# Context and first mask loaded in alternating halves, and the key projection's parts behind the first attention

## The chip, the cores and the metric

The kernel runs on all eight NeuronCores of one Trainium2 chip (two dies of four cores). Each core has the engines TensorE (PE, matrix products into the accumulator memory PSUM), VectorE (DVE), ScalarE (ACT), GpSimd (POOL) and SyncE (SP, which here issues every transfer). The engines run their own instruction streams and meet through semaphores. The metric is the device time in microseconds of the slowest core. The cores don't speak to each other: each computes 32 of the 128 output columns of one of the two batch items, and repeats everything ahead of the last layer.

## The reference

Six layers are added to `x` one after another (2 x 128 x 128, context 2 x 2048 x 128):

```python
x = x + L0_xattn(layernorm(x), ctx, ctx, mask_if1)        # one head, 2048 keys: the part that is changed
x = x + L0_attn(layernorm(x))                             # chunked recurrence with decay
x = x + L0_ffn(layernorm(x))                              # 8 experts, top 2
x = x + L1_xattn(layernorm(x), ctx, ctx, fside, mask_ik1) # 16 heads, 2048 keys
x = x + L1_attn(layernorm(x))                             # causal, one head
x = x + L1_ffn(layernorm(x))                              # 16 soft experts

def L0_xattn(query, key, value, mask):
    q, k, v = query @ Wq + bq, key @ Wk + bk, value @ Wv + bv
    scores = where(mask == 0, -1e9, q @ k.T / sqrt(128))
    return (softmax(scores) @ v) @ Wo + bo
```

## The kernel before, in words

Everything is written out by hand: one program for each engine, with a wait where another engine's result is needed. Nothing reorders it, so the order on an engine is the order of the source. `link` makes the engine wait for its own instruction, `step` only counts it.

**Start.** SP issues ten loads in one row: `start` (identity, x, small weights), the whole transposed context `ctx_t` (128 x 2048, signal `ctxt_in`), the first mask `mask0` (128 x 2048 integers, `mask0_in`, the first half of the tile `early`), `first` (the weights of the first products), the context by rows `ctx_r`, `second`, `slots`, `third`, `mask1` and `g_t`. In the meantime PE multiplies `ones` by `ones` (`keep_busy`, L948), with counts from the table `BUSY`: 8 while the loads come, 6 named "context".

**First attention, first half.** The queries are folded with the key weights into `t0` (DVE, L612). PE forms the scores of four quarters of 512 keys straight from the context (L969), one PSUM bank each. A product of 32-bit numbers is two PE instructions ("passes") in the trace, so four quarters are eight. The mask's row of quarter 0 is turned into numbers by DVE (L619), those of quarters 1 to 3 by ACT (L391). DVE adds each row to its quarter and keeps the running minimum (L625, four times), then works out the arguments of the exponential (L630 to L633). ACT exponentiates quarter by quarter (L413), with `first_part(0)` between the second and the third.

**First attention, second half.** PE transposes the four exponentiated quarters (`transpose_first`, L993); DVE copies quarters 0, 1 and 3 (`copy_p0`, L658), ACT quarter 2 (L416) into `p0_t`; PE weighs the context rows with them (`weigh_context`, L1003, sixteen products of two passes). DVE copies the sum to `t1` (L680), PE multiplies it by the folded output weights (L1020), DVE adds it to x (L684, the first new x). Its normalised form is at L589, after statistics (L574 to L576) and the inverse root on POOL (L329).

**The second attention's keys.** The same PSUM banks 0 to 3 then take the projected keys of `L1_xattn` (`project_keys`, L974, one call for each quarter of 512). Each half of 1024 keys is split into three bf16 parts: `first_part` (ACT, L397) rounds two banks to the first part, `without_first` (DVE, L645, once for each quarter) subtracts it, `second_part` (ACT, L401) rounds the rest, `third_part` (DVE, L652, each quarter) takes what is left. SP saves each part to DRAM as it comes (L268), in a fixed order: first parts, second parts, third part of half 0; it reloads half 0 by heads, saves the third part of half 1, and reloads that. The second attention's first scores (L1113) wait for these reloads. Banks 0 to 3 next take the projected values (`project_values`, L1034), each bank once `without_first` has read it.

Small jobs for the next layers stand between: ACT exponentiates the decay table (L421), copies folded weights (L424, L426), values (L405) and the recurrence's product (L429), and then the transposed rows (L433).

## Time and profile before

| | before |
|---|---|
| three runs | 152.21, 153.37 and 165.84 us, median 153.37 |
| profiled execution | time 152.73 us, span of the slowest core 149.8 us |
| spans of cores 0 to 7 | 149.8, 146.6, 147.9, 149.6, 149.1, 148.0, 148.7, 149.3 us |
| busy share of the span | PE 90%, PE's weight loads 62%, DVE 73%, ACT 62%, POOL 37% |
| loads ahead of the first attention | `start` 258 KB, context 1,024 KB, mask 1,024 KB, `first` 273 KB |

The span runs from the first to the last instruction of the slowest core; the time of the execution is some 3 us longer. In the rows, a time in brackets is how long the engine stood idle before the instruction, and who released it; where an instruction stands for a group, xN gives how many. The granted clock (PEclk) is the share of full speed that TensorE's clock had by the profiler's record; the rate at which its passes follow one another is read beside it.

### The profile page before, as it was taken

How to read it: one execution, taken by the hardware profiler on the slowest of the kernel's cores; microseconds unless marked ns; L12 is line 12 of the kernel's file. 1: busy time of each engine (PE TensorE's matmuls, PEld its weight loads, DVE VectorE, ACT ScalarE, POOL GpSimd, SP SyncE). 2: the span in 40 equal slices, each digit the busy share in tenths (PEclk: the TensorE clock that was granted, in tenths of full speed). 3: DMA queues.
4: the chain of work that ended last, by engine and by line, in shares of the span. 5: the costliest groups of instructions: out<-in, count | busy, mean ns of one | idle time of the engine just before them, and what ended most of it. 6: DMA issues, size and time to landing. Idle time of an engine off the chain costs nothing.

```text
span 149.8 us, 2904 instructions; the slowest of 8 cores (146.6 to 149.8 us)
## 1 busy us (share of the span) xinstructions
PE 134.8 (90%) x1086; PEld 92.8 (62%) x1086; DVE 109.8 (73%) x246; ACT 92.5 (62%) x156; POOL 55.1 (37%) x65
## 2 busy tenths in 40 slices
PE   7799998995986997999999999999986759999993
PEld 7693488663854755666666666657755548464652
DVE  0514786788487999999999999996632354989852
ACT  3805396669276779998989898989124204853440
POOL 5103200110109766766666666666951010000000
PEclk9999999999598699999999999999999996999999
DMA  6999999942246899999940000006980000000000
GB/s 123 214 305 331 298 338 341 371 152 64 71 130 152 175 154 198 199 230 426 362 201 0 0 7 0 2 4 175 210 179 0 0 0 0 0 0 4 2 0 4
DMA packets 5437, 20.31 MB, mean 136 GB/s; under 512 B 944, under 2 KB 1072, under 8 KB 4400
## 3 DMA queue, kind: packets, MB, share of 16 engines
q1 hardware_dynamic: 5424, 20.13, 49.4%
q8 instruction: 8, 0.13, 0.4%
q14 instruction: 5, 0.04, 0.1%
HBM read 18.54 MB, written 1.59 MB: 134 GB/s over the span
## 4 chain that ended last, share of the span: by engine, by line
PE 70%; DVE 12%; issue 9%; ACT 3%; DMA 2%; POOL 1%; POOLq 0%; DVEq 0%
PE ps L1132 19%; PE ps L1151 11%; PE ps L1113 5%; PE ps L1251 4%; DVE lg L778 4%; PE ps L969 3%; PE ps L1003 2%; PE ps L1228 2%; PE ps L974 2%; DMA start<-in_start 2%; PE ps L948 2%; PE ps L1260 2%; PE ps L1034 2%; PE ps L1271 2%; PE ps L1302 1%
## 5 line engine op out<-in xcount | busy, mean ns | idle before, releaser
L367 POOL TENSOR_TENSOR weighted<-pc,g_t 128x512 f32<-128x512 f32 x30 | 37.8, 1283 | 18.0 <-ACT pc L477 18.0
L778 DVE CUSTOM_DVE_ANT_0 lg<-ps,mask 128x2048 f32<-128x2048 f32 x16 | 36.6, 2288 | 2.3 <-PE ps L1113 1.9
L468 ACT ACTIVATE lg<-lg,cols 128x2048 f32<-128x2048 f32 x16 | 32.1, 2005 | 8.5 <-DVE cols L778 8.4
L1132 PE MATMUL ps<-start,lg 128*128 128x128 f32 x256 | 35.6, 284 | 0.9 <-ACT lg L468 0.9
L1132 PEld LDWEIGHTS ps<-start,lg 128*128 128x128 f32 x256 | 28.1, 144 | 13.2 <-issue 6.6
L788 DVE TENSOR_TENSOR weighted<-ps,g_t 128x512 f32<-128x512 f32 x34 | 21.7, 682 | 1.7 <-PE ps L1132 1.7
L1151 PE MATMUL ps<-weighted,v 128*32 128x256 f32 x256 | 16.7, 384 | 0.0
L329 POOL TENSOR_TENSOR rstd<-ve,minus_half 128x1 f32<-128x1 f32 x6 | 3.3, 555 | 34.5 <-DVE ve L576 34.5
L477 ACT ACTIVATE pc<-ps 128x512 f32<-128x512 f32 x30 | 16.0, 582 | 0.0
L948 PE MATMUL ps<-ones 128*128 128x128 f32 x66 | 12.8, 353 | 1.0 <-POOL ones L332 1.0
L948 PEld LDWEIGHTS ps<-ones 128*128 128x128 f32 x66 | 11.6, 261 | 1.7 <-POOL ones L332 1.0
L1113 PE MATMUL ps<-keys_space,queries 56*128 56x512 bf16 x64 | 9.9, 390 | 1.7 <-DVE cols L778 1.7
L1151 PEld LDWEIGHTS ps<-weighted,v 128*32 128x32 f32 x256 | 6.9, 109 | 5.4 <-issue 2.0
L543 ACT ACTIVATE weighted<-ps 128x256 f32<-128x256 f32 x8 | 3.1, 382 | 5.6 <-PE ps L1260 5.6
L1034 PE MATMUL ps<-second,context 128*128 128x128 f32 x32 | 6.0, 311 | 0.0
L521 ACT ACTIVATE lg<-ps,cols 128x128 f32<-128x128 f32 x4 | 1.4, 366 | 7.0 <-DVE cols L855 7.0
L1034 PEld LDWEIGHTS ps<-second,context 128*128 128x128 f32 x32 | 5.4, 231 | 0.5 <-issue 0.5
L413 ACT ACTIVATE lg<-lg,cols 128x512 f32<-128x512 f32 x4 | 3.2, 803 | 3.1 <-DVE cols L633 3.1
L1251 PE MATMUL ps<-context,lg 128*64 128x256 f32 x32 | 5.1, 395 | 0.0
L391 ACT ACTIVATE early<-early,cols 128x512 f32<-128x512 int32 x3 | 1.9, 712 | 5.0 <-DMA early<-in_mask 5.0
L969 PE MATMUL ps<-context,t 128*128 128x512 f32 x8 | 4.9, 774 | 0.0
L889 DVE SCALAR_TENSOR_TENSOR weighted<-ps,cols,keys_space 128x256 f32<-128x256 f32 x8 | 3.9, 484 | 1.4 <-PE ps L1251 1.1
(260 smaller groups left out, 218.4 us busy)
## 6 DMA issues: line engine op xcount, KB each, us to landing
early<-in_wu SPq DMA_DIRECT2D x1, 2048.0 KB, 15.0
context<-in_wg SPq DMA_DIRECT2D x1, 2048.0 KB, 20.5
keys_space<-in_bgu SPq DMA_DIRECT2D x2, 1024.0 KB, 10.9
keys_space<-k_dram SPq DMA_DIRECT2D x12, 160.0 KB
k_dram<-saved SPq DMA_DIRECT2D x6, 256.0 KB, 5.5
context<-in_ctx_t SPq DMA_DIRECT2D x1, 1024.0 KB, 7.8
early<-in_mask SPq DMA_DIRECT2D x1, 1024.0 KB, 10.6
context<-in_ctx_r SPq DMA_DIRECT2D x1, 1024.0 KB, 14.3
```

What stands on the lines that cost most here:

```text
L367: pool.tensor_tensor(weights[i // 2 % 2][:, 4 * q:4 * q + 4, i % 2, :], pc[:, n % COPIES, :].rearrange("p (c n) -> p c n", c=4), g_t[:, 4 ...
L468: act.activation(ring[i % 3], ring[i % 3], ACT.Exp, bias=mn[:, i % 3:i % 3 + 1], scale=-1.0, accum_out=den1[:, i:i + 1]).then_inc(s["exp_r ...
L477: act.activation(pc[:, n % COPIES, :], ps[:, BANK[i, q], :], ACT.Copy).then_inc(s["pt_copied"], 1)
L778: dve.tensor_tensor_reduce(ring[i % 3], ps[:, 0:4, :].rearrange("p a n -> p (a n)"), mask1[:, :], 1.0, FAR, ALU.add, ALU.min, mn[:, i % 3: ...
L788: dve.tensor_tensor(weights[i // 2 % 2][:, 4 * q:4 * q + 4, i % 2, :], ps[:, BANK[i, q], :].rearrange("p (c n) -> p c n", c=4), g_t[:, 4 * ...
L948: mm(ps[:, bank, 0:128], ones[:, :], ones[:, :], start=True, stop=True)
L969: mm(ps[:, q, :], t0[:, :], ctx_t[:, q * 512:(q + 1) * 512], start=True, stop=True).then_inc(s["s0_psum"], 1)
L1034: ins = mm(ps[:, t // 4, t % 4 * 128:t % 4 * 128 + 128], ctx_t[:, t * 128:(t + 1) * 128], w["wv1"], start=True, stop=True)
L1113: ins = mm(ps[:, 2 * tile + half, :], queries[rows, i, :], keys[rows, i, half * 512:(half + 1) * 512], start=True, stop=True)
L1132: ins = tp(ps[:, bank, n * 128:(n + 1) * 128], ring[i % 3][:, c * 128:(c + 1) * 128], ident)
L1151: ins = mm(ps[32 * j:32 * j + 32, VALUE_BANKS[g], 0:256], v[:, c, 32 * (i // 4):32 * (i // 4) + 32], weights[g % 2][:, c, :, :].rearrange( ...
L1251: ins = mm(ps[64 * j:64 * j + 64, bank + p % 2, 0:F1], slots_t[:, 2 * p + j, :], weight[:, 2 * p + j, :], start=True, stop=True)
```

## The change

Five edits belong together. The table `BUSY` has 1 for "context" instead of 6. SP loads context and mask in halves of 1024 columns, alternating, so it issues two loads more; PE waits for the half it needs, ACT turns the mask's rows 0, 1 and 3 into numbers, DVE row 2 between its second and third quarter. ACT's four exponentials stand in one row, and `first_part(0)` behind them; `first_part(1)` moves behind `second_part(0)` and the decay table, `second_part(1)` behind the recurrence's copy. PE's `project_keys(3)` moves behind the last context product. On DVE `without_first(2)` and `without_first(3)` move behind the first new x, and `third_part(0, 0)` ahead of it.

```diff
-BUSY = {"loads": 8, "context": 6, ...
+BUSY = {"loads": 8, "context": 1, ...
...
             sp.dma_start(start[:, :], a["start"]).then_inc(s["start_in"], 16)
-            sp.dma_start(ctx_t, a["ctx_t"]).then_inc(s["ctxt_in"], 16)
-            sp.dma_start(mask0.bitcast(I32), a["mask0"]).then_inc(s["mask0_in"], 16)
+            for half in range(2):
+                at = slice(half * HALF, (half + 1) * HALF)
+                sp.dma_start(ctx_t[:, at], a["ctx_t"][:, at]).then_inc(s[f"ctxt_in{half}"], 16)
+                sp.dma_start(mask0[:, at].bitcast(I32), a["mask0"][:, at]).then_inc(s[f"mask0_in{half}"], 16)
...
-            act.wait_ge(s["mask0_in"], 16)
-            for q in range(1, 4):
+            for q in (0, 1, 3):
+                act.wait_ge(s[f"mask0_in{q // 2}"], 16)
                 row = mask0[:, q * 512:(q + 1) * 512]
                 act.activation(row, row.bitcast(I32), ACT.Relu, scale=-MASKED, bias=wide_bias).then_inc(s["mask0_wide"], 1)
...
             for q in range(4):
-                if q == 2:
-                    first_part(0)
                 row = lg[:, 0, q * 512:(q + 1) * 512]
                 act.activation(row, row, ACT.Exp, bias=bias0, scale=nflag, accum_out=den0_parts[:, q:q + 1])\
                    .then_inc(s["s0_exp"], 1)
+            first_part(0)
             act.wait_ge(s["pt0_psum"], 3)
             act.activation(p0_t[:, 1024:1536], ps[:, P0_BANKS[2], :], ACT.Copy).then_inc(s["pt0_act"], 1)
-            first_part(1)
             second_part(0)
...
-            second_part(1)
+            first_part(1)
...
             act.activation(t0[:, :], ps[:, 7, 0:N], ACT.Copy).then_inc(s["v0_ready"], 1)
+            second_part(1)
...
-            dve.wait_ge(s["mask0_in"], 16)
-            link(dve.tensor_scalar(mask0[:, 0:512], mask0[:, 0:512].bitcast(I32), 0, MASKED, ALU.is_equal, ALU.mult))
             for q in range(4):
                 at = slice(q * 512, (q + 1) * 512)
-                if q:
-                    dve.wait_ge(s["mask0_wide"], q)
+                if q == 2:
+                    dve.wait_ge(s["mask0_in1"], 16)
+                    link(dve.tensor_scalar(mask0[:, at], mask0[:, at].bitcast(I32), 0, MASKED, ALU.is_equal, ALU.mult))
+                else:
+                    dve.wait_ge(s["mask0_wide"], (1, 2, None, 3)[q])
...
             step(dve.reciprocal(rinv0, den0))
-            without_first(2)
...
-            without_first(3)
+            third_part(0, 0)
...
-            normalise(x[1], 1)
+            normalise(x[1], 1, lambda: without_first(2))
...
             keep_transpose(1)
-            third_part(0, 0)
+            without_first(3)
...
-            pe.wait_ge(s["ctxt_in"], 16)
             for q in range(4):
+                pe.wait_ge(s[f"ctxt_in{q // 2}"], 16)
                 mm(ps[:, q, :], t0[:, :], ctx_t[:, q * 512:(q + 1) * 512], start=True, stop=True).then_inc(s["s0_psum"], 1)
...
-            project_keys(3)
             pe.wait_ge(s["ctxr_in"], 16)
...
             weigh_context(3)
+            project_keys(3)
```

The lines of the changed kernel stand up to two lower: L969 is L970, L1020 is L1021, L684 is L685, L589 is L590.

On PE, from the dummy products named "context" to the second context product, before (rows print one product, so a pair of passes, and x6 stands for six products; `ps` is PSUM, L969 the scores, L974 the key projection, L993 the transposes, L1003 the context products):

```order
L948 MATMUL ps<-ones 128x128 x6
L969 MATMUL ps<-context,t 128x512 [waits ctxt_in,qp_ready]
L969 MATMUL ps<-context,t 128x512 x3
L974 MATMUL ps<-context,first 128x512 [waits s0_masked,first_in]
L974 MATMUL ps<-context,first 128x512 [waits s0_masked]
L980 MATMUL ps<-first 128x128 [waits fold_src]
L981 MATMUL ps<-wob,ones 128x128
L974 MATMUL ps<-context,first 128x512 [waits s0_masked]
L993 MATMUL ps<-start,lg 128x128 [waits s0_exp]
L993 MATMUL ps<-start,lg 128x128 x3
L974 MATMUL ps<-context,first 128x512 [waits s0_masked]
L1003 MATMUL ps<-weighted,context 128x128 [waits pt0_ready,ctxr_in]
```

and of the change:

```order
L949 MATMUL ps<-ones 128x128
L970 MATMUL ps<-context,t 128x512 [waits ctxt_in0,qp_ready]
L970 MATMUL ps<-context,t 128x512 [waits ctxt_in0]
L970 MATMUL ps<-context,t 128x512 [waits ctxt_in1] x2
L975 MATMUL ps<-context,first 128x512 [waits s0_masked,first_in]
L975 MATMUL ps<-context,first 128x512 [waits s0_masked]
L981 MATMUL ps<-first 128x128 [waits fold_src]
L982 MATMUL ps<-wob,ones 128x128
L975 MATMUL ps<-context,first 128x512 [waits s0_masked]
L994 MATMUL ps<-start,lg 128x128 [waits s0_exp]
L994 MATMUL ps<-start,lg 128x128 x3
L1004 MATMUL ps<-weighted,context 128x128 [waits pt0_ready,ctxr_in]
```

Five dummies are gone, the scores wait for two signals, and the last L975 has left the place between transposes and context products; it stands now behind the sixteenth of them:

```order
L1004 MATMUL ps<-weighted,context 128x128 [waits pt0_ready]
L1004 MATMUL ps<-weighted,context 128x128 x3
L975 MATMUL ps<-context,first 128x512 [waits s0_masked]
L1021 MATMUL ps<-folds,t 128x128 [waits fold_ready,o0_ready]
L1023 MATMUL ps<-second 128x128 [waits second_in]
```

On ACT, from the exponentials (L413) to the recurrence's copy or the last `second_part` (L397 is `first_part`, L401 `second_part`), before:

```order
L413 ACTIVATE lg,cols<-lg,cols 128x512 [waits s0_args]
L413 ACTIVATE lg,cols<-lg,cols 128x512
L397 ACTIVATE saved<-ps,first 128x1024 [waits first_in,kp_psum]
L413 ACTIVATE lg,cols<-lg,cols 128x512 x2
L416 ACTIVATE weighted<-ps 128x512 [waits pt0_psum]
L397 ACTIVATE saved<-ps,first 128x1024 [waits kp_psum]
L401 ACTIVATE saved<-early 128x1024 [waits kp_left]
L421 ACTIVATE second<-second,cols 128x128 [waits decay_one,second_in]
L401 ACTIVATE saved<-early 128x1024 [waits kp_left]
L424 ACTIVATE write_read<-ps 128x136 [waits weights_psum]
L426 ACTIVATE second<-ps 128x512 [waits weights_psum]
L405 ACTIVATE v<-ps 128x512 [waits vp_psum]
```

and of the change, where they are L399 and L403:

```order
L413 ACTIVATE lg,cols<-lg,cols 128x512 [waits s0_args]
L413 ACTIVATE lg,cols<-lg,cols 128x512 x3
L399 ACTIVATE saved<-ps,first 128x1024 [waits first_in,kp_psum]
L417 ACTIVATE weighted<-ps 128x512 [waits pt0_psum]
L403 ACTIVATE saved<-early 128x1024 [waits kp_left]
L421 ACTIVATE second<-second,cols 128x128 [waits decay_one,second_in]
L399 ACTIVATE saved<-ps,first 128x1024 [waits kp_psum]
L424 ACTIVATE write_read<-ps 128x136 [waits weights_psum]
L426 ACTIVATE second<-ps 128x512 [waits weights_psum]
L407 ACTIVATE v<-ps 128x512 [waits vp_psum]
L429 ACTIVATE t<-ps 128x128 [waits v0_psum]
L403 ACTIVATE saved<-early 128x1024 [waits kp_left]
```

The exponentials stand in one row with the first L399 behind them, the second L399 has moved behind the decay table (L421), and the second L403 behind the recurrence's copy (L429). On DVE, from the copies of the transposed quarters (L658, L660) to the first new x (L684, L685), before:

```order
L658 COPY weighted<-ps 128x512 [waits pt0_psum] x2
L645 SCALAR_TENSOR_TENSOR early<-ps,first,saved 128x512 [waits kp_first] x2
L665 TENSOR_TENSOR xb<-start,first 128x128 [waits fold_ready]
L666 TENSOR_TENSOR xb<-xb,folds 128x128 [waits dve_chain]
L658 COPY weighted<-ps 128x512 [waits pt0_psum]
L669 TENSOR_REDUCE cols<-cols 128x1 [waits s0_exp]
L670 RECIPROCAL cols<-cols 128x1 [waits dve_chain]
L645 SCALAR_TENSOR_TENSOR early<-ps,first,saved 128x512 [waits kp_first]
L680 COPY t<-ps 128x128 [waits o0_psum]
L645 SCALAR_TENSOR_TENSOR early<-ps,first,saved 128x512 [waits kp_first]
L684 SCALAR_TENSOR_TENSOR x<-ps,cols,xb 128x128 [waits dve_chain,y0_psum]
```

and of the change:

```order
L660 COPY weighted<-ps 128x512 [waits pt0_psum] x2
L647 SCALAR_TENSOR_TENSOR early<-ps,first,saved 128x512 [waits kp_first] x2
L667 TENSOR_TENSOR xb<-start,first 128x128 [waits fold_ready]
L668 TENSOR_TENSOR xb<-xb,folds 128x128 [waits dve_chain]
L660 COPY weighted<-ps 128x512 [waits pt0_psum]
L671 TENSOR_REDUCE cols<-cols 128x1 [waits s0_exp]
L672 RECIPROCAL cols<-cols 128x1 [waits dve_chain]
L681 COPY t<-ps 128x128 [waits o0_psum]
L654 TENSOR_TENSOR saved<-early,saved 128x512 [waits kp_second]
L685 SCALAR_TENSOR_TENSOR x<-ps,cols,xb 128x128 [waits dve_chain,y0_psum]
```

Up to the third copy nothing has moved: two subtractions (L647) with a wait for `kp_first`, which ACT signals at the end of `first_part`, and two additions still stand ahead of it. Behind it `without_first` has left, and one `third_part` (L654) has come in.

## Rows read from the trace of the kernel before

**Rows 1.** Spans and granted clock of the cores.

```profile
core 0: 149.8 us, clock 0.966
core 1: 146.6 us, clock 0.970
```

**Rows 2.** Chain of waits, core 0: start us, length us, engine, line, instructions.

```profile
8.43 2.77 PE ps L948 x12
11.20 4.71 PE ps L969 x8
15.91 1.72 PE ps L974 x4
...
18.07 0.86 PE ps L974 x2
18.93 0.94 PE ps L993 x8
...
23.38 1.95 PE ps L1003 x16
...
25.70 0.49 PE ps L1020 x2
```

**Rows 3.** Timeline of PE's weight loads, core 0, in the score product.

```profile
12.70 0.34 PEld L969 LDWEIGHTS ps<-context,t 128*128 128x128 f32 x1 [0.52 <-issue]
13.55 0.23 PEld L969 LDWEIGHTS ps<-context,t 128*128 128x128 f32 x1 [0.52 <-issue]
14.03 0.19 PEld L969 LDWEIGHTS ps<-context,t 128*128 128x128 f32 x1 [0.24 <-issue]
```

**Rows 4.** Timeline of core 1, PE and DVE, 8 to 13 us.

```profile
8.60 3.67 PE L969 MATMUL ps<-context,t 128*128 128x512 f32 x8 [0.19 <-DMA context<-in_ctx_t]
...
11.67 0.43 DVE L619 TENSOR_SCALAR early<-early 128x512 f32<-128x512 int32 x1 [4.26 <-DMA early<-in_mask]
...
12.99 1.98 PE L974 MATMUL ps<-context,first 128*128 128x512 f32 x4 [0.71 <-DMA first<-in_first]
```

**Rows 5.** Timeline of DVE, core 0, 7 to 29 us.

```profile
7.90 0.35 DVE L612 TENSOR_SCALAR t<-ps,folds 128x128 f32<-128x128 f32 x1 [0.96 <-PE ps L960]
...
12.36 0.43 DVE L619 TENSOR_SCALAR early<-early 128x512 f32<-128x512 int32 x1 [3.48 <-DMA early<-in_mask]
13.06 0.69 DVE L625 CUSTOM_DVE_ANT_0 lg<-ps,early 128x512 f32<-128x512 f32 x1 [0.27 <-PE ps L969]
...
15.22 0.75 DVE L625 CUSTOM_DVE_ANT_0 lg<-ps,early,cols 128x512 f32<-128x512 f32 x1
...
16.08 0.75 DVE L625 CUSTOM_DVE_ANT_0 lg<-ps,early,cols 128x512 f32<-128x512 f32 x1
...
20.61 1.40 DVE L645 SCALAR_TENSOR_TENSOR early<-ps,first,saved 128x512 f32<-128x512 f32 x2
...
23.42 0.69 DVE L658 COPY weighted<-ps 128x512 f32<-128x512 f32 x1 [0.88 <-PE ps L993]
...
26.23 0.35 DVE L684 SCALAR_TENSOR_TENSOR x<-ps,cols,xb 128x128 f32<-128x128 f32 x1
...
28.01 0.35 DVE L589 TENSOR_SCALAR xn<-x,mv,rstd 128x128 f32<-128x128 f32 x1 [0.69 <-POOL rstd L329]
```

**Rows 6.** Timeline of ACT, core 0, 12 to 32 us.

```profile
12.36 1.95 ACT L391 ACTIVATE early<-early,cols 128x512 f32<-128x512 int32 x3 [4.97 <-DMA early<-in_mask]
17.45 0.81 ACT L413 ACTIVATE lg<-lg,cols 128x512 f32<-128x512 f32 x1 [3.15 <-DVE cols L633]
...
19.06 1.09 ACT L397 ACTIVATE saved<-ps,first 128x1024 bf16<-128x1024 f32 x1
...
31.50 0.28 ACT L433 ACTIVATE xnt<-ps 128x128 f32<-128x128 f32 x1 [1.35 <-PE ps L943]
```

**Rows 7.** Busy us by engine, PEclk, DMA share, GB/s of a stretch, core 0.

```profile
37.00:41.00 4.00, 4.00 (x19) 3.42 (x17) 1.94 (x8) 1.14 (x3) 0.55 (x1) 0.57 0.26 69
```

**Rows 8.** Timeline of PE, core 2, first scores of the second attention.

```profile
41.92 0.60 PE L1113 MATMUL ps<-keys_space,queries 56*128 56x512 bf16 x4 [0.70 <-DMA keys_space<-k_dram]
```

4 lines of the change are left out of this document (2 added, 2 removed).

## The prediction

> **What bounds the kernel now.** Four views, in this order. First the spans of the cores: the slowest core sets the time, and cores 0 and 1 run the same program with spans of 149.8 and 146.6 us [rows 1]. The sum is therefore made on core 0. Second the chain of waits of core 0: from 8.43 us until behind the context products TensorE (PE) never stands still; twelve passes of the dummy product, eight of the score product, then key projections, transposes and context products follow without a gap, each piece starting where the last ends [rows 2]. So before 25 us PE's order and speed set the end. Third PE's speed: in the score product L969 the weight loads of core 0 start 0.85 us apart, then 0.48, once the clock has risen near 13.6 us [rows 3]; core 1 has all eight passes of it in 3.67 us, core 0 needs 4.71 [rows 2, 4], which is three passes at 0.855 and five at 0.43. An instruction of 512 columns is two passes, so a score quarter costs 1.71 us at the low level and 0.86 at the high one. These are the two levels 1.2 and 2.4 GHz; the granted clock shows such a low stretch openly only later (0.57 as mean of 37 to 41 us, with PE busy throughout) [rows 7]. Fourth the engines beside it: DVE, the vector engine, waits 3.48 us for the whole mask and only then works through the quarters; ACT, the scalar engine, likewise [rows 5, 6].
>
> **Part 1: dummies 6 to 1, halves of context and mask.** Five dummies are ten passes, 10 x 2.77/12 = 2.3 us [rows 2]. The queries were ready at 7.90 + 0.35 = 8.25 us [rows 5], so PE can start the scores at 8.43 + 0.46 = 8.89 if half the context is there. Landings: on core 1 the whole context releases L969 at 8.60, the mask (as large) L619 at 11.67, 3.07 us later [rows 4]. Core 0's mask is there at 12.36 [rows 5, 6], so its context at about 9.3 and, if bytes set the pace, the four halves at about 7.8, 9.3, 10.8 and 12.36. Neither half of the context is then late for PE.
> Score passes on core 0, low level until 13.6: quarters end at 10.60, 12.31, 13.81 and 14.67, where before the last ended at 15.91 [rows 2]. DVE follows a quarter by 0.15 us (the first ended at 11.20 + 1.71 = 12.91, L625 began at 13.06) and takes 0.86 from one to the next (15.22 to 16.08) [rows 2, 5]: quarter 0 at 10.75 (its mask row, 0.7 us of ACT from 9.3, is ready), quarter 1 at 12.46, conversion of row 2 (0.43) from 13.32, quarter 2 at 13.96, quarter 3 at 14.82 instead of 16.08. The first exponential followed quarter 3 by 1.37 us (16.08 to 17.45) [rows 5, 6], hence 16.19. **Gain so far 1.26 us** of the 2.3: the rest is low clock (five passes and a half run before 13.6 now, where it was three) and the conversion, which had stood in DVE's wait for PE.
> Two more issues on SP delay each later load's issue by two issue times; I take nothing for it, since landings are far behind issues. How much a transfer of its own costs is not shown; bounds: below, nothing; above, on core 1 the 273 KB of `first` release L974 at 12.99, 1.32 after the mask, where its bytes at 3.07 us per 1,024 KB need 0.82 [rows 4]: 0.5 us each, 1.0 for two. The last half at 13.4 still meets DVE, which is only free to convert at 13.32. So between those ends the sum does not move.
>
> **Part 2: four exponentials in one row.** Before, the third waited behind `first_part(0)`: 17.45 to 19.06 for two exponentials, then 1.09 [rows 6]. Now they start at 16.19, 17.00, 17.80 and 18.61, and `first_part(0)` runs 19.41 to 20.50. PE: key projections 0, 1 until 16.39 (1.72), two folds until 16.8 (0.44), projection 2 until 17.7 (0.86) [rows 2]; transposes 0 and 1 follow, neither waits for its exponential. What waits is DVE: its order was not changed, so both `without_first` and two row additions still stand ahead of `copy_p0(3)`, and they need the `first_part(0)` that is now later. 20.54 + 1.40 (two of L645) + 0.56 for the two additions (an estimate of 0.28 each, from the 0.35 of the 128-column rows and 0.43 of the 512-column one) puts `copy_p0(3)` at 22.5, ready at 23.2 (0.69) [rows 5]. Context product 3, eight passes (sixteen took 1.95, [rows 2]), runs 23.2 to 24.2, where it ended at 25.33. So PE idles about 0.7 us, and from exponential to context sum it takes 8.0 us instead of 7.9. **Gain left 1.1 us.** DVE's chain took the place of PE's.
>
> **Part 3: last projection behind the context products.** Formerly 0.86 us of PE inside its gapless run; now it stands between the sum and L1020. That product started 0.37 us after the sum (25.33 to 25.70) and DVE used it 0.53 later [rows 2, 5]. It now starts after 24.15 + 0.86 = 25.0, so x1 at 25.53 instead of 26.23. The projection costs 0.86 - 0.37 = 0.5 us here. **Gain left 0.70 us.**
>
> **Part 4: the later key parts.** `first_part(1)` on ACT can start at 25.0 and ends at 26.1; `without_first(2)` (0.74) fills DVE's idle between variance and root: L684 to L589 took 1.78 us with 0.69 idle [rows 5], the statistics end at 26.5, so 27.3 for both. It is hidden to within 0.1; without that cover it would cost 0.74. `without_first(3)` takes the place of an equal `third_part`. `second_part(1)` (1.06 us) goes into ACT's 1.35 us before L433 [rows 6]. SP's saves of half 1 now leave late (two of five), and what is queued behind them is save and reload of half 0, so the first scores. Cores with slack show what waits there: on core 2 the first scores stand 0.70 us for the reload [rows 8], core 0 shows no such row. Cost there between nothing and 0.7; I take nothing, as on core 0 PE comes to these scores late.
> Behind 28 us nothing is changed, and all is carried to the end. Sum against the profiled execution (span 149.8, time 152.73): 152.73 - 0.70 = **152.0 us**. The median of the three runs is 153.37 (152.21 lowest, 165.84 highest), so the forecast lies 0.9% below it.
>
> **Two rules of the skill against this change.** The rows show that core 0 only reaches the high level after 5 us of gapless PE, and five dummies are part of that run [rows 2, 3]; I keep the rise at 13.6, because scores step directly into the dummies' place. The Trainium skill, page "TensorE: Matmul & The Clock Gate", section "What's actually happening", says that the default is throttled and activity releases it; by that rule, gaps in PE's work on a core that comes too early for its half would keep it at 1.2 GHz (rival A). The rows show a 1,024 KB transfer landing 3.07 us after one of the same size [rows 4], queue full; halves then cost bytes only. The Trainium skill, page "DMA: Bandwidth & Descriptors", section "Bandwidth", wants transfers batched to 1 MiB or more; with the fit on the same page (2.0 us fixed) my estimate is 2 us more per tensor split, unless they overlap, and the sum would lose its gain (rival B).
>
> **The rivals.**
> A, slower than before: the clock rises later. Place: the score product. If the low level lasts through all eight passes, they end at 8.89 + 6.84 = 15.73, 1.06 us later than forecast, and everything behind follows: 153.1 us. It decides from a rise at about 15.1 us on, where the 0.70 are used up. For it: fewer dummies. Against: on core 0 PE stays as dense as before. Chance 0.13.
> B, clearly slower: a half costs as much as a whole, 3.07 us each: last half of the mask at 12.4 + 6.1 = 18.5; conversion, two quarters (0.86 each) and 1.37 behind it put the first exponential at 21.2 instead of 17.45: about 156.5 us. It decides once that half lands later than 14.0. Against: mask to `first` is only 1.32 us. Chance 0.05.
> C, no difference: DVE, ACT or the key reload costs 0.5 to 0.7 more than taken (a wait at L1113 on core 0 as on core 2 [rows 8]): 152.6 us. Chance 0.17.
> D, faster: the shift keeps PE's idle piece out of the stretch that ends in the fall near 37.5 us. The mean 0.57 over 4 us means 3.4 us at the low level with PE busy [rows 7], half of it 1.7; core 2's wait of 0.70 [rows 8] would come up in its place: 1.0 net, 151.0 us. 
>
> **How the numbers follow.** The likeliest gives 152.0. The range takes in D and its neighbours below and A above with half a microsecond of scatter, as the two lower runs shown differ by 1.16: 150.6 to 153.6. Two per cent, about what a measurement of this kernel can tell from no change, is 3.1 us: under 150.3 is reached only if D adds to more than I see (0.10); over 156.4 only by B and its like (0.06); within: 0.84.
>
> **What would show it.** In the changed profile: scores start near 8.9 on the slowest core, quarter passes 1.71 then 0.86 us; first exponential near 16.2; `copy_p0(3)` near 22.5 right behind row additions, with PE idle before context product 3; L1021 about 0.8 us behind the sum, released by the projection; L590 at about 27.3 without a longer wait; first scores not released by a transfer. I am wrong if the halves do not land earlier than the wholes, if slow passes last beyond 14 us, or if core 0's kind is no longer the slowest.

## The result, and the profile after

The changed kernel took 154.24 us (median of 4 runs, 153.61 to 154.81). Its ratio to the kernel before is **1.0119, 95% interval 1.0076 to 1.0162**: about 1.2% slower, 1.8 us. Two of the four runs of before in the same comparison (165.84 and 167.27 us) were in a slower state that kernels here fall into at times, so the ratio leaves such runs out and their median, 159.61 us, is no measure of that kernel. The forecast was 152.0, in a range of 150.6 to 153.6. The profiled execution took 154.81 us. First the spans, beside [rows 1] (core 0 had 149.8, core 1 146.6):

```profile
core 0: 149.0 us, clock 0.966
core 1: 150.1 us, clock 0.955
...
core 5: 152.7 us, clock 0.933
```

Core 0, on which the sum was made, is no longer the slowest. Its own span is 0.8 us shorter, close to the 0.7 forecast, but not by what was forecast, as shown below; every other core but 2 and 4 now has 150 us or more, and core 5 sets the time of this execution. The chain of waits of core 5 (start, length, engine and line) shows why. It stands beside [rows 2], where PE had no gap:

```profile
2.09 11.51 DMA context<-in_ctx_t
13.60 0.04 issue
13.65 3.33 PE ps L970 x4
16.98 2.06 PE ps L975 x4
...
30.61 0.49 PE ps L1048 x2
31.10 0.24 PE ps L1049 x2
31.36 0.28 ACT t L429
31.64 0.95 ACT saved L403
32.61 0.52 SPq L270
33.13 0.04 issue
33.17 3.03 DMA k_dram<-saved
...
38.80 2.84 DMA k_dram<-saved
...
43.50 2.37 DMA keys_space<-k_dram
45.87 0.05 issue
45.92 1.03 PE ps L1114 x3
```

The reader is to see two new stretches in which the end hangs on a transfer. The first is the second half of the context, issued at 2.09 and landed at 13.60 us; the whole context had landed at 8.60 on core 1 [rows 4]. The second begins at 31.64 with `second_part(1)`, which the change moved to here, and runs over SP's saves, a reload, one more save and a reload to the first scores of the second attention at 45.92. The page of the profile puts DMA at 13% of the chain, where before it was 2%.

The landings in the head, from the timelines of ACT, PE and weight loads (in brackets the idle time and who ended it), core 0 and then core 5:

```profile
9.31 1.33 ACT L393 ACTIVATE early<-early,cols 128x512 f32<-128x512 int32 x2 [1.92 <-DMA early<-in_mask]
14.28 0.72 ACT L393 ACTIVATE early<-early,cols 128x512 f32<-128x512 int32 x1 [3.64 <-DMA early<-in_mask]
14.93 1.98 PE L975 MATMUL ps<-context,first 128*128 128x512 f32 x4 [0.47 <-DMA first<-in_first]
```

```profile
13.64 0.30 PEld L970 LDWEIGHTS ps<-context,t 128*128 128x128 f32 x2 [3.55 <-DMA context<-in_ctx_t]
14.89 0.72 ACT L393 ACTIVATE early<-early,cols 128x512 f32<-128x512 int32 x1 [3.88 <-DMA early<-in_mask]
```

The first half of the mask is there at 9.31, as forecast; the second lands 2 us *later* than the whole mask did (12.36, [rows 5, 6]), and `first` follows at 14.93, for which PE of core 0 had not waited before. POOL waits for `first` on every core, so its row tells when `first` has landed; core 5, before and then after:

```profile
12.80 0.61 POOL L339 TENSOR_SCALAR wob<-first 128x128 f32<-128x128 f32 x1 [7.63 <-DMA first<-in_first]
```

```profile
15.64 0.61 POOL L341 TENSOR_SCALAR wob<-first 128x128 f32<-128x128 f32 x1 [10.22 <-DMA first<-in_first]
```

In the mean of the eight cores this row starts at 13.04 us before and at 14.52 after. DVE of core 0, the rows that answer to [rows 5]:

```profile
7.91 0.35 DVE L613 TENSOR_SCALAR t<-ps,folds 128x128 f32<-128x128 f32 x1 [0.96 <-PE ps L961]
...
10.97 0.69 DVE L627 CUSTOM_DVE_ANT_0 lg<-ps,early 128x512 f32<-128x512 f32 x1 [2.08 <-PE ps L970]
...
12.67 0.75 DVE L627 CUSTOM_DVE_ANT_0 lg<-ps,early,cols 128x512 f32<-128x512 f32 x1 [1.00 <-PE ps L970]
...
14.35 0.43 DVE L623 TENSOR_SCALAR early<-early 128x512 f32<-128x512 int32 x1 [0.93 <-DMA early<-in_mask]
14.81 0.75 DVE L627 CUSTOM_DVE_ANT_0 lg<-ps,early,cols 128x512 f32<-128x512 f32 x1
...
15.61 0.75 DVE L627 CUSTOM_DVE_ANT_0 lg<-ps,early,cols 128x512 f32<-128x512 f32 x1
...
21.36 1.41 DVE L647 SCALAR_TENSOR_TENSOR early<-ps,first,saved 128x512 f32<-128x512 f32 x2 [1.19 <-ACT saved L399]
...
23.21 0.68 DVE L660 COPY weighted<-ps 128x512 f32<-128x512 f32 x1
...
26.22 0.35 DVE L685 SCALAR_TENSOR_TENSOR x<-ps,cols,xb 128x128 f32<-128x128 f32 x1 [0.20 <-PE ps L1021]
...
28.00 0.35 DVE L590 TENSOR_SCALAR xn<-x,mv,rstd 128x128 f32<-128x128 f32 x1
```

The first pass starts 2.1 us earlier than before, the last only 0.47, and the first new x, `x[1]`, falls at 26.22 where it was 26.23: on core 0 the whole head has come to nothing. Last the first scores, core 7, beside [rows 8] where the wait was 0.70:

```profile
44.80 1.03 PE L1114 MATMUL ps<-keys_space,queries 56*128 56x512 bf16 x4 [2.41 <-DMA keys_space<-k_dram]
```

All eight cores have such a wait now: on PE 0.30 us on core 0 and 0.24 on core 2, 1.35 to 2.41 on the rest.

Where the loss stands is plainest in the mean of the eight cores. `x[1]` starts 0.26 us later than before (25.47 to 25.73), DVE's masking of the first scores 0.98 us later (44.29 to 45.27). From there to the end it takes 104.3 and 104.4 us in the mean, but on single cores 103.0 to 105.4 us before and 103.6 to 105.6 after. So most of the loss has come in between `x[1]` and the first scores, and which core is the slowest also hangs on a part that the change did not touch. Core 0 shows that too: its masking begins where it did, and the 0.8 us by which its span is shorter lie behind it. Before, and then after:

```profile
45.10 2.28 DVE L778 CUSTOM_DVE_ANT_0 lg<-ps,mask 128x2048 f32<-128x2048 f32 x1
```

```profile
45.09 2.28 DVE L779 CUSTOM_DVE_ANT_0 lg<-ps,mask 128x2048 f32<-128x2048 f32 x1
```

### The profile page after: what moved, and what is told of

It reads as the page before. It is cut to its first block, busy times and chain, and to the rows that moved or that the text cites. A ratio compares the mean times of both kernels' runs of the same rounds, so it can differ in the third digit from the quotient of the medians.

```text
span 152.7 us, 2886 instructions; the slowest of 8 cores (147.4 to 152.7 us)
## 1 busy us (share of the span) xinstructions
PE 134.1 (88%) x1076; PEld 89.6 (59%) x1076; DVE 109.6 (72%) x246; ACT 92.8 (61%) x156; POOL 55.0 (36%) x65
## 4 chain that ended last, share of the span: by engine, by line
PE 67%; DMA 13%; issue 8%; DVE 4%; SPq 4%; ACT 2%; POOLq 0%; POOL 0%; DVEq 0%
PE ps L1133 20%; PE ps L1152 10%; DMA context<-in_ctx_t 8%; PE ps L1114 6%; PE ps L1252 4%; DMA k_dram<-saved 4%; PE ps L1004 3%; PE ps L975 2%; SPq L276 2%; PE ps L970 2%; PE ps L1097 2%; PE ps L1234 2%; PE ps L1261 2%; PE ps L1229 2%; PE ps L1272 2%
## 5 line engine op out<-in xcount | busy, mean ns | idle before, releaser
L1133 PEld LDWEIGHTS ps<-start,lg 128*128 128x128 f32 x256 | 28.6, 145 | 12.8 <-issue 7.3
L1114 PE MATMUL ps<-keys_space,queries 56*128 56x512 bf16 x64 | 10.8, 419 | 1.8 <-DMA keys_space<-k_dram 1.4
L949 PE MATMUL ps<-ones 128*128 128x128 f32 x56 | 10.3, 332 | 1.0 <-POOL ones L334 1.0
L949 PEld LDWEIGHTS ps<-ones 128*128 128x128 f32 x56 | 9.2, 242 | 1.8 <-POOL ones L334 1.0
L970 PE MATMUL ps<-context,t 128*128 128x512 f32 x8 | 6.5, 974 | 2.4 <-DMA context<-in_ctx_t 2.4
L970 PEld LDWEIGHTS ps<-context,t 128*128 128x128 f32 x8 | 2.2, 299 | 5.4 <-DMA context<-in_ctx_t 3.5
L464 ACT ACTIVATE queries<-ps 128x512 bf16<-128x512 f32 (+2 forms) x5 | 2.5, 510 | 4.3 <-PE ps L1097 4.3
L1035 PE MATMUL ps<-second,context 128*128 128x128 f32 x32 | 5.0, 275 | 0.0
L413 ACT ACTIVATE lg<-lg,cols 128x512 f32<-128x512 f32 x4 | 3.2, 802 | 2.9 <-DVE cols L635 2.9
## 6 DMA issues: line engine op xcount, KB each, us to landing
early<-in_wu SPq DMA_DIRECT2D x1, 2048.0 KB, 13.6
```

Of the source, the lines that this page charges most:

```text
L949: mm(ps[:, bank, 0:128], ones[:, :], ones[:, :], start=True, stop=True)
L970: mm(ps[:, q, :], t0[:, :], ctx_t[:, q * 512:(q + 1) * 512], start=True, stop=True).then_inc(s["s0_psum"], 1)
L1035: ins = mm(ps[:, t // 4, t % 4 * 128:t % 4 * 128 + 128], ctx_t[:, t * 128:(t + 1) * 128], w["wv1"], start=True, stop=True)
L1114: ins = mm(ps[:, 2 * tile + half, :], queries[rows, i, :], keys[rows, i, half * 512:(half + 1) * 512], start=True, stop=True)
L1133: ins = tp(ps[:, bank, n * 128:(n + 1) * 128], ring[i % 3][:, c * 128:(c + 1) * 128], ident)
```

## The experiments

Three theories. **T1**: the divided loads make what lands last in the head later. **T2**: the later key parts hold back the keys' way through memory. **T3**, the rival: fewer filler products lower the clock. Every ratio is to the kernel before, run beside it; that of the change rests on four runs of each kernel, the others on 6 to 13 of their own. "Span" is the mean of the eight cores' spans over the same runs as the ratio, less that of the kernel before, in us (uncertain by 0.2 to 0.3); for the change itself those spans of before are not on record. The other measures in the table are read from the timelines of all eight cores of one profiled execution: the mean start of ACT's last conversion that waits for mask; the mean and the latest start of `bias0` (DVE, just ahead of the exponentials); the median time from there to `x[1]`; the mean time from `bias0` to the moment at which the reloaded keys release PE's weight load, on the cores that wait for them; and in how many cores the first scores' masking begins later than 3.6 us after the query (DVE's L749, in the changed kernel L750; 3.56 is its least).

```
kernel                 ratio (95%)              span   mask   bias0 mean/last  to x[1]  to keys  late
before                 1                        0      11.84  16.11 / 17.19     9.18    27.03    2
after                  1.0119 (1.0076, 1.0162)  -      13.63  16.27 / 18.27     9.46    28.02    6
whole loads            1.0040 (1.0006, 1.0074)  +0.66  11.79  15.79 / 16.67     9.45    27.56    6
head only              1.0057 (1.0020, 1.0093)  +0.45  13.59  16.20 / 17.94     9.07    27.74    8
one filler only        0.9991 (0.9954, 1.0028)  -0.04  12.00  16.35 / 17.54     9.04    26.81    6
saves' order           1.0043 (0.9998, 1.0089)  +0.32  13.33  16.05 / 17.28     9.48    27.38    6
whole + saves' order   1.0007 (0.9984, 1.0030)  +0.57  11.85  16.30 / 16.88     9.46    27.21    6
one row only           0.9998 (0.9977, 1.0019)  +0.39  12.02  16.06 / 16.86     9.25    27.23    6
late parts only        0.9983 (0.9954, 1.0012)  +0.45  12.02  16.08 / 17.00     9.04    27.27    7
halves in sequence     1.0100 (1.0068, 1.0131)  +1.26  -      16.32 / 17.37     9.46    27.72    7
early projection       1.0043 (1.0017, 1.0070)  +0.69  12.05  16.23 / 17.19     9.25    27.30    5
split by rows          1.0267 (1.0206, 1.0328)  +3.84  15.38  20.09 / 21.06     9.42    27.17    6
keys first             0.9959 (0.9931, 0.9988)  -0.27  11.95  16.32 / 17.91     9.04    -        0
rest, keys first       0.9990 (0.9955, 1.0026)  +0.08  12.63  16.90 / 17.72     9.46    -        0
context halved         1.0009 (0.9967, 1.0051)  +0.53  12.93  16.84 / 17.61     9.04    26.98    4
mask halved            0.9967 (0.9919, 1.0015)  +0.16  -      16.40 / 17.69     9.04    26.96    7
```

`bias0` scatters between the executions without a reason in the code (15.79 to 16.90 us in the mean with whole loads). The time to `x[1]` is the same to 0.05 us on most cores of a kernel, but up to 1 us longer on some (9.96 us on core 7 before), once by 2.5. A "-" stands where too few cores waited: for the last piece of the mask, or for the keys (one core with keys first, two with the rest).

The row of `first` on POOL has a number for every kernel: in the mean of the cores it starts at 12.94 to 13.63 us in the nine kernels with whole loads, at 14.18 with the context halved, 13.71 with the mask halved, 14.78 with head only, 13.87 in sequence and 15.94 split by rows. The DMA engines also moved less: up to 12 us, in the mean of the cores, 231 GB/s before, 230 with one filler, 220 with the context halved, 214 with the mask halved, 217 in sequence, 210 with head only, 208 after and 184 split by rows.

**Whole loads.** The changed kernel with

```
-for half in range(2): load ctx_t[:, half]; load mask0[:, half]
+load ctx_t; load mask0          # ACT widens rows 1, 2, 3, DVE row 0
```

> The changed kernel with its loads as before: context and mask each one transfer, the mask's rows by ScalarE 1, 2, 3 and VectorE 0; one filler product, the row of exponentials, the late projection and the late key parts stay. Theory 1 (the divided loads cost the head: the second halves and the packed weights `first` land later, which delays context product 2 by 1 to 2 us on cores like 5): the second context half's wait goes, `first` lands near 13.6 us on core 0 instead of 14.9, the first exponential of every core starts between 15.3 and 16.5 us, and the time is 1.5 to 2.5 us under the changed kernel's, a ratio to the kernel before of 0.995 to 1.003. Theory 2 (the later key parts, which make the first scores of the second attention wait for the reloaded keys, carry the loss): ratio 1.006 to 1.012, and the wait for keys_space at the first scores stays at 0.3 to 2.4 us or grows, since the head is earlier but the keys are not. Theory 3 (fewer filler products, so a lower granted clock in the head): ratio 1.008 to 1.015 with a granted clock of 0.5 in part of 8 to 16 us.

Measured 1.0040, between the bands of T1 and T2: 0.8% of the 1.2% are gone, 1.2 us where T1 wanted 1.5 to 2.5. The mask is back at 11.8 us. Six cores are still late at the first scores, as T2 says. T1 explains most of it by the value (the two intervals all but touch) and not all.

**Head only.** The opposite: the kernel before with halves and one filler.

> The kernel before with the head of the change alone: halves of context and mask in turn, ScalarE widening rows 0, 1, 3 and one filler product; exponentials, projection of the last quarter and key parts as before. Theory 1 (divided loads): most of the loss is here, ratio 1.005 to 1.012; the second context half releases TensorE at 11.5 to 13.7 us on several cores and core 5's first exponential is at 18 us or later. Theory 2 (key parts): ratio 0.990 to 1.000, since the cause is not in this kernel, and the first scores wait no longer for the keys than before (0 to 1.0 us). Theory 3 (clock after fewer fillers): 1.003 to 1.012, with the second half there in time and the clock low.

1.0057, so the divided loads cost without the key parts as well. Core 1 shows a wait for `first` of 2.18 us on PE. T1's word on core 5 missed: its `bias0` is at 16.12 us here, and core 0 is the last, at 17.94. T2's claim that the keys would be no later here failed: they are back 27.74 us after `bias0`, 0.9 us later than with one filler and whole loads (26.81). So the divided loads go with later saves and reloads in the same queue as well, and in the mean the loss shows there and not ahead of it: `bias0` is no later than with one filler (16.20 and 16.35), but from the query to the masking of the first scores it takes 4.47 us, against 3.85.

**One filler only.** `"context": 6` to `1`.

> The kernel before with one filler product ahead of the context products instead of six, nothing else. Theories 1 and 2: the context products begin when the whole context has landed (8.6 to 9.0 us) on every core, at most 1.5 us earlier than before on core 0 and not at all on core 1, and the mask lands as before at 11.2 to 12.5 us: ratio 0.993 to 1.000. Theory 3 (the fillers hold the granted clock up, without them the context products run at 0.5 and the rise comes later than 15 us): ratio 1.003 to 1.010.

0.9991. With whole loads T3 falls, and no gain either: five fillers, 2.3 us of PE, were hidden in the wait for context and mask, because the whole mask lands near 12 us in either case (11.84 and 12.00) and `bias0` is no earlier. Divided loads with all six fillers were not run, so whether fillers would help a core that waits for its second half is open.

**Saves' order.** The changed kernel with

```
 save_keys(1, 0)
-wait second part of half 1; save_keys(1, 1)
 wait k_parts 2; save_keys(2, 0)
+wait second part of half 1; save_keys(1, 1)
```

> The changed kernel with SyncE's saves in another order: the third key part of half 0 is saved ahead of the second part of half 1, nothing else. In the changed kernel that save was issued at 31.7 us on core 0 though its rows were ready at 30.1. Theory 2 (the reload of half 0 is late by what is queued ahead of it, and the first scores wait for it): the save is issued near 30.8 us, the reload begins 0.9 us earlier (near 33.8 us on core 0), the wait for keys_space at the first scores falls from 2.4 to about 1.5 us on core 7 and vanishes on core 0, and the time is 0.5 to 1.2 us under the changed kernel's: ratio to before 1.003 to 1.009. Theory 1 (loads only): time unchanged within 0.3 us, ratio 1.010 to 1.014.

1.0043, below the changed kernel's interval by its value, though the two intervals overlap. The reload begins at 33.38 on core 0 (34.65 in the changed kernel) and the keys come 0.64 us earlier. SP (start, length of the issue, line) of the changed kernel, core 0:

```profile
31.11 1.17 SPq L270 DMA_DIRECT2D k_dram<-saved  x2
34.65 1.89 SPq L276 DMA_DIRECT2D keys_space<-k_dram  x3
36.59 0.52 SPq L278 DMA_DIRECT2D keys_space<-k_dram  x1
37.15 0.55 SPq L270 DMA_DIRECT2D k_dram<-saved  x1
40.09 1.83 SPq L276 DMA_DIRECT2D keys_space<-k_dram  x3
```

The third part of half 0 was ready at 30.12 + 0.68 = 30.80; its save is the second of the two issues at 31.11, behind one that waits for ACT's `second_part(1)`. Behind both is a second queueing that I had not seen: the last save of half 1 goes out only after four reload issues (37.15), and the scores need the reload of both halves.

**Whole loads and saves' order.**

> Both repairs at once: the changed kernel with whole loads and with the third key part of half 0 saved ahead of the second part of half 1. Alone, whole loads gave 1.004 and the saves' order 1.0043, against 1.012 for the change. If theories 1 and 2 are two separate causes that add (0.8% each, one in the head, one in the keys' way to memory and back), this gives 0.993 to 1.000, with the first exponential at 15.2 to 16.6 us and the keys back 27.1 to 27.5 us after `bias0` on an undisturbed core. If both repairs reach the same 0.8% (the wait for the keys in either case), it stays at 1.002 to 1.006.

1.0007: both repairs together bring back all of the loss, within the interval. It falls between the two expectations: the causes do not add in full. Each repair alone takes 0.8% from the changed kernel (1.0119 to 1.0040 and to 1.0043), but only another 0.3% where the other is already made. Both bring the keys nearer to where they were before (28.02 to 27.56 and to 27.38), which suggests that they share part of one gain. By the mean span 0.57 us are still there.

**One row only.** The kernel before with one filler, and `first_part(0)` behind the four exponentials.

> The kernel before with one filler product and the first key part of half 0 behind all four exponentials; projection of the last quarter, later key parts and loads as before. Its pair is the kernel with one filler product alone (0.9991), in which `bias0` to x[1] took 9.04 us on every core. Forecast of my prediction's second step: the exponentials 2 and 3 run about 2.1 us earlier than there, but `copy_p0(3)` waits behind the two row additions that need the first key part, so only 0 to 0.3 us of it reaches x[1] (8.8 to 9.1 us from `bias0`). Key side: half 0 starts later, so the keys are back 0 to 0.5 us later (26.7 to 27.2 us after `bias0`). Together 0.997 to 1.002. Rival: the row does shorten the way (x[1] 8.0 us after `bias0`) and the ratio is 0.990 to 0.996.

0.9998. The way to `x[1]` is 9.25 us instead of 9.04: not shorter, 0.21 longer, above the expected band. The row gives PE nothing, since DVE waits for the later key part, here on core 4 (L644 is `without_first` in this kernel, L397 `first_part`):

```profile
21.14 1.41 DVE L644 SCALAR_TENSOR_TENSOR early<-ps,first,saved 128x512 f32<-128x512 f32 x2 [1.19 <-ACT saved L397]
```

The mean span is 0.39 us longer, and the keys are 0.42 us later (27.23).

**Late parts only.**

> The kernel before with one filler product and only the later key parts of the change: ScalarE's first part of half 1 behind the decay exponential, its second part of half 1 behind the copy of the read-out, VectorE's additions and third part in the changed order; exponentials, projection and loads as before. Theory 2 says that this alone holds back the keys: SyncE saves the second part of half 1 (ready near 31 us) ahead of the third part of half 0, so the keys are back 27.3 to 28.3 us after `bias0` instead of 26.6 to 26.9 us, and the first scores wait 1 to 2 us for them: ratio 1.003 to 1.009. Rival (the late parts lie in idle time and cost nothing, what my prediction took; the late projection is what delays them): 0.997 to 1.002 and keys back within 0.2 us of the pair's.

0.9983: T2's number failed. The keys are 0.46 us later in the mean and seven cores are late at the scores. The time of the slowest core does not show it; the mean span, 0.45 us longer, does.

**Halves in sequence.** Context, context, mask, mask.

> The changed kernel with its four half loads in another order: both halves of the context, then both of the mask. It tells whether the alternation or the number of transfers makes them late. Whole loads landed at 8.0 to 9.7 us (context) and 11.2 to 12.8 us (mask); in the changed kernel the second halves landed at up to 13.7 and 15.4 us. If it is the alternation (the first half of the mask goes ahead of the second half of the context), the second context half is there by 9.7 us and the second mask half by 12.8 us, and the time is near that with whole loads: 1.002 to 1.006. If each transfer more costs time in itself, the last half of the mask still lands at 13 to 15 us and the ratio stays at 1.009 to 1.014.

1.0100: alternation is not what costs the time. It does move the mask: the second half is there by 13.0 on the cores that wait for it, as expected for the case that alternation is the cause. But `first` lands at 13.6 to 14.5 on the five cores that wait for it, and the slowest cores are two of these. So the landing of the mask alone does not carry the loss.

**Early projection.** Whole loads, and `project_keys(3)` back between the transposes.

> The changed kernel with whole loads (that one gave 1.004) and with the projection of the last key quarter back between the transposes, so that the late projection alone is undone. The late projection adds its 0.2 us between the context sum and the folded product and makes ScalarE's first part of half 1 wait to 26 us. With it `bias0` to x[1] took 9.45 us; with the row of exponentials alone 9.24, with neither 9.04. If the late projection carries what is left of the loss: x[1] 9.24 us after `bias0`, the second part of half 1 and with it the saves about 0.6 to 0.9 us earlier, keys back 26.9 to 27.5 us after `bias0`, ratio 0.998 to 1.001. If it is not the projection but the later key parts: ratio 1.002 to 1.005 and the keys as late as with it (27.2 to 27.9 us).

1.0043, the same as with the late projection (1.0040), though `x[1]` comes 0.20 us earlier. So the late projection is not what costs. Row and later parts together do, though the time of neither alone shows a cost (0.9998 and 0.9983). The mean spans show one for each, 0.39 and 0.45 us, and 0.69 for both. Why the time shows it only here is open: the times to `x[1]` and to the keys are nearly those with the row alone (9.25 and 27.30, beside 9.25 and 27.23).

**Split by rows.** Four transfers, alternating, of 64 partitions with 8 KB each.

> The kernel before with one filler product and context and mask each split into two transfers that alternate as in the change, but by rows (64 partitions with their full 8 KB) in place of columns (128 partitions with 4 KB each); whoever used a tensor waits for both its transfers. It tells two causes of the late second halves apart. If it is the short rows (4 KB packets: 918 packets under 8 KB instead of 375 up to 16 us, at 150 to 240 GB/s instead of 250 to 340), the whole mask is there at 11.2 to 12.8 us as with undivided loads, and the ratio is 0.997 to 1.002. If it is the number of transfers, or their alternation, the mask is complete only at 13 to 15 us, `first` at 14 to 16 us, and the ratio is 1.005 to 1.015.

1.0267, by far the worst and above both expectations. Short packets are not the cause here: 352 packets under 8 KB up to 16 us on core 5, no more than before the change (396), and yet the whole mask arrives 3.7 us later than on the same core before (11.70). For the halves by columns they stay possible: there the same core has 880.

```profile
15.36 1.95 ACT L393 ACTIVATE early<-early,cols 128x512 f32<-128x512 int32 x3 [8.68 <-DMA early<-in_mask]
```

**Keys first.** The kernel before with one filler and

```
 DVE: row_statistics(x[2])
-     embedding_statistics(0, 1)     # now where third_part(1, 1) stood
+     third_part(1, 0)               # third_part(1, 1) where this one stood
 SP:
+     wait k_parts 4; save_keys(2, 1)
      wait k_saved0; load_keys(0, 0)
-     wait k_parts 4; save_keys(2, 1)
```

> An attempt to beat both: the kernel before with one filler product, VectorE forming the third key part of half 1 earlier (in the place of two embedding statistics behind the row statistics of x[2], and these later), and SyncE saving it ahead of the first reload. Nothing of the change's loads, exponentials or projection. In the kernel with one filler product (0.9991) this save was issued at 35.0 to 36.5 us, behind four reload issues, and the first scores waited for the keys on seven of eight cores. If the wait for the keys is what bounds the first scores, the save moves to near 34.5 us, the keys are back 25.0 to 26.0 us after `bias0` instead of 26.6 to 26.9, the wait goes and the first scores begin 3.56 us after the query (3.8 to 4.1 there): 0.3 to 0.8 us, ratio 0.993 to 0.997. Rival: the wait is hidden by what follows (the clock, the exponentials), and the ratio stays at 0.998 to 1.001.

0.9959, interval 0.9931 to 0.9988: **faster than both kernels**, than the one before by 0.4%. Against the kernel with one filler (0.9991) the intervals overlap; the mean span is 0.27 us shorter than before, with one filler 0.04. SP and PE of core 7:

```profile
33.80 0.52 SPq L268 DMA_DIRECT2D k_dram<-saved  x1
34.37 1.87 SPq L274 DMA_DIRECT2D keys_space<-k_dram  x3
36.28 0.66 SPq L276 DMA_DIRECT2D keys_space<-k_dram  x1
36.99 1.80 SPq L274 DMA_DIRECT2D keys_space<-k_dram  x3
```

```profile
42.43 0.61 PE L1113 MATMUL ps<-keys_space,queries 56*128 56x512 bf16 x4
```

The save is out before the reload, both reloads follow each other, and PE enters the scores without a wait; with one filler alone this row on core 7 read `[0.94 <-DMA keys_space<-k_dram]`.

**The rest of the change, keys first.** Whole loads, the changed order of everything else, and the same cure.

> The changed kernel with whole loads (1.004) and with the keys' way shortened as in the kernel that beat both (0.9959): the third part of half 1 formed earlier on VectorE, and all saves ahead of the first reload, the third of half 0 ahead of the second of half 1. What is left of the change is the row of exponentials, the late projection and the later key parts. If the 0.5% that these cost is the wait for the keys, no core waits for them any more, the first scores begin 3.56 us after the query on every core, and only the 0.41 us of the longer way to x[1] (9.45 against 9.04 us) is left: ratio 0.997 to 1.000. If the loss lies elsewhere: 1.002 to 1.005.

0.9990, as forecast for the case that keys carry the cost: no core is late at the scores. Against 1.0040 with whole loads alone the key wait was thus worth 0.5% by the values; these intervals overlap too, but the mean spans (+0.66 and +0.08 us) bear it out. And the rest of the change is 0.3% behind the kernel with keys first, of which the 0.4 us more to `x[1]` are just that size. The intervals of these two overlap.

**Context halved, mask halved.** One more transfer each, in the kernel with one filler.

> The kernel before with one filler product (0.9991) and the context in two halves by columns, one behind the other, then the whole mask: one transfer more, no alternation. If every transfer more in the head costs: the mask lands 0.5 us or more later than the 11.2 to 12.8 us of the undivided loads, `first` at 13.5 to 14.5 us, ratio 1.002 to 1.006. If only alternation costs: the mask lands as before, nothing else moves (the first two products run earlier, which nobody waits for), ratio 0.997 to 1.001.

> The kernel before with one filler product (0.9991) and the mask alone in two halves behind the whole context, widened as in the change (ScalarE rows 0, 1, 3, VectorE row 2). If every transfer more costs as much as the earlier first half brings: the first half lands near 10.3 us and VectorE's first pass starts 1 to 1.5 us earlier than with a whole mask, the second lands at 12.5 to 13.5 us, `bias0` falls at 15.5 to 16.8 us as before, ratio 0.998 to 1.003. If a transfer more costs nothing: second half by 12.3 us, `bias0` at 14.6 to 15.4 us, about 0.8 us earlier, ratio 0.993 to 0.997, provided that the keys' way lets it through.

With the context in halves the mask lands at 12.93 us in the mean, later than in each of the nine kernels with whole loads (11.79 to 12.63), and `first` at up to 15.16 us; the ratio 1.0009 does not separate the two expectations, and the mean span is 0.53 us longer. With the mask in halves the second half lands at 12.2 to 12.8 us on the four cores that waited for it; `bias0` is no earlier, and the time (0.9967, interval up to 1.0015) is not shown to differ from before. One cut thus costs little time; two, in front of everything, cost more.

## Why the prediction was wrong

**Where it failed.** The step of part 1: "if bytes set the pace, the four halves at about 7.8, 9.3, 10.8 and 12.36", and behind it "Two more issues on SP delay each later load's issue by two issue times; I take nothing for it". Measured on core 0: 9.3 for the second piece, as said, but 14.28 for the fourth. My bound from above, 13.4, was 0.9 us short, and I had concluded that "between those ends the sum does not move". The gain at the first exponential is 17.45 - 17.02 = 0.43 us, not 1.26.

**What the runs show in its place.** With two more transfers at the head of the queue the mask is complete 1.6 us later in the mean (13.59 against 12.00 us, head only against one filler), `first` 1.7 us later (14.78 against 13.12) and at up to 16.3 us on a core, and the time 0.7% longer (1.0057 to 0.9991). Part of the delay is a lower rate: up to 12 us 210 GB/s are moved instead of 230, so 0.24 MB fewer; at the 0.3 MB per us that both kernels move from 10 to 14 us, some 0.8 us (an estimate). The other order and the longer packets do not rescue it (1.0100, 1.0267). Why a further transfer lowers the rate is not settled; the fillers (0.9991 with whole loads) and the alternation (1.0100 without it) are not the only cause. Nor is the whole path from the landings to the time shown, as the mean `bias0` is not later.

**The second step that failed** is in part 4: "Cost there between nothing and 0.7; I take nothing, as on core 0 PE comes to these scores late". The queue was named rightly (saves of half 1 ahead of save and reload of half 0), its price was not: the wait is up to 2.41 us, 1.35 or more on six cores, and its cure is worth 0.5% by the values (1.0040 to 0.9990), some 0.8 us. I priced it on core 0, where the wait is 0.30, and the other cores pay it. By themselves the later parts cost 0.45 us in the mean span and nothing in the time (0.9983); with the row of exponentials they cost time too (1.0043).

**The third is the frame**: "The sum is therefore made on core 0". Its number for that core was right (span 149.0, forecast about 149.1) by luck: `x[1]` came 0.69 us later than forecast, and the 0.8 us were won behind the first scores, where "nothing is changed". Core 0 is also not of a slower kind: among the 23 runs of the kernel before that the first four experiments' ratios use, it is never the slowest, core 7 is it 8 times. The time is that of whichever core is the slowest in the run, and the change made most of them slower. Core 5 pays most: its context half at 13.6, and then four score passes in 3.33 us. On this core PE had idled 2.38 us, and the granted clock from 14 to 16 us was 0.53 (columns as in [rows 7]):

```profile
14.00:16.00 2.00, 2.00 (x4) 0.75 (x3) 1.00 (x2) 0.72 (x1) 0.36 (x1) 0.53 1.07 390
```

The same four passes on core 6, whose half landed a microsecond earlier:

```profile
12.59 1.98 PE L970 MATMUL ps<-context,t 128*128 128x512 f32 x4 [3.40 <-DMA context<-in_ctx_t]
```

There the granted clock was 1.00 from 12 to 16 us, so some 1.4 us on core 5 are low clock. The Trainium skill's page "TensorE: Matmul & The Clock Gate", section "What's actually happening", has the clock held down by default and released by activity; on core 5 the trace agrees in part: low, at 0.53, behind the idle piece, though still 1.00 from 12 to 14 us, when PE mostly stood idle. On core 6 it does not: the idle piece was longer, 3.40 us, and the clock stayed at 1.00.

**Right, by their steps.** Scores start at 8.87 (forecast 8.89); on core 0 the passes go from 0.86 to 0.43 us apart at 13 us, so rival A did not come about there. `copy_p0(3)` stands right behind the row additions, 6.19 us after the first exponential (forecast 6.3), PE idles 0.62 us ahead of context product 3 (0.7), and from first exponential to the end of the context sum it takes 8.08 us (8.0). That is the point of part 2: DVE's order made the row of exponentials worth nothing, and the run with the row alone shows it (9.25 against 9.04, where part 2 had put 0.1 us). `without_first(2)` is hidden: L590 1.78 us behind `x[1]`, as before. The late projection was mis-sized: 0.5 forecast, 0.20 measured (9.45 to 9.25), because L1021 now starts 0.26 us ahead of `x[1]` (25.96 in core 0's chain), where L1020 had started 0.53 ahead [rows 2, 5].

**The rivals.** A, a low clock that lasts beyond 14 us, came about on core 5 alone and not on core 0, for which the sum was made. B had the direction and the point of decision ("once that half lands later than 14.0": 14.28 on core 0, 14.89 on core 5), but not the mechanism: two cuts cost 1.6 us in the mean, where it had 6.1, so a half does not cost what a whole does. The Trainium skill's page "DMA: Bandwidth & Descriptors", section "Bandwidth", asks for transfers of 1 MiB or more; the runs agree in sign (210 GB/s against 230), and with 1.6 us for two splits they stay below my estimate of 2 us each. C, the wait at the first scores, came true beside it at the upper end and beyond. D did not: on core 0 the granted clock from 37 to 41 us was 0.60, as before (0.57 [rows 7]). I gave B 0.05 and C 0.17 and no chance to both, though nothing excludes their coming together.

## What to carry to other kernels

Before a load is cut in pieces, ask what is queued behind the last piece: the first piece gains, everything behind pays for each further transfer, and the gain only counts if the last piece is not the one that is waited for. When work is moved later that a DMA queue waits for in fixed order, follow that queue to its last consumer, on the cores with slack and not only on the slowest, since they can become the slowest. Where the slowest core changes from run to run, look at the mean of the spans beside the time: it showed costs of 0.4 us that the time hid. A wait that only the other cores show (0.70 us for the keys on core 2 before the change) is worth an edit of its own: of all edits tried, shortening that way is the only one shown to be faster than the kernel before (0.9959).

## Not expected of the hardware

Splitting by rows, 64 partitions each with full 8 KB rows, was much worse than splitting by columns: the mask complete at 15.4 us in the mean against 13.6, 11.5 to 14.6 us until the whole context was there (7.9 to 10.3 where a core waited for the whole), and 2.7% on the time. The rate moved fell with it, from the view of the transfers up to 16 us, core 5, before the change, halved by columns (the changed kernel) and split by rows:

```profile
DMA packets 780, 4.11 MB, mean 257 GB/s; under 512 B 80, under 2 KB 80, under 8 KB 396
```

```profile
DMA packets 995, 3.65 MB, mean 228 GB/s; under 512 B 103, under 2 KB 103, under 8 KB 880
```

```profile
DMA packets 703, 3.42 MB, mean 214 GB/s; under 512 B 96, under 2 KB 96, under 8 KB 352
```

By rows there are about as many packets per MB as before the change (206 and 190), and 17% less is moved; by columns there are more (273), and 11% less is moved. Why is open. And five filler products on PE, 2.3 us of it, changed the time by nothing that could be measured in either direction.
